# Two gated cross-attention blocks on eight cores: layer 0 scores a second head pair from the projections, tokens are laid four to a partition, bulk loads move behind the stack transfers

## Chip, cores and metric

The kernel runs on all eight cores of one Trainium2 chip. Each core computes one of eight batch entries by itself; weights are copied to all. The metric is the time of one execution in device microseconds (us), that of the slowest core.

## What is computed

Two flamingo-style blocks over x (512 tokens of 256 features) with a context of 512 rows, all in f32 with 16 heads of 16. The kernel calls the three attentions layers 0, 1 and 2 (layers 0 and 2 are cross attention; layer 1, self attention, is part of the first feed-forward, ahead of its mixture of experts).

```python
def attention(q, k, v, Wq, bq, Wk, bk, Wv, bv, Wo, bo, mask=None):   # heads h, queries l, keys p
    scores = einsum('hld,hpd->hlp', heads(q @ Wq.T + bq), heads(k @ Wk.T + bk)) / 4
    if mask is not None: scores = where(mask, scores, -1e8)
    return merge(softmax(scores) @ heads(v @ Wv.T + bv)) @ Wo.T + bo

x = x + tanh(g_xattn[0]) * attention(layernorm(x), ctx, ctx, ..., mask)         # layer 0
h = layernorm(x)                                                                # first feed-forward
h = h + attention(rms(h) * ln1, ...)                                            # layer 1, no biases
h = h + moe(rms(h) * ln2)              # 8 experts, top 2, silu(x w1) * (x w3), then w2
x = x + tanh(g_ffn[0]) * h
x = x + tanh(g_xattn[1]) * attention(layernorm(x), ctx, ctx, ...)               # layer 2, no mask
x = x + tanh(g_ffn[1]) * lora_moe(x)   # 8 experts of rank 64, top 2, gelu
```

## The kernel before

All matrix products that need f32 precision are made in two rounded parts (high and low) and three products. Engines have hand-written programs of their own, ordered by semaphores: PE (TensorE) multiplies, ScalarE (ACT) and VectorE (DVE) read PSUM, GpSimd (POOL) makes low parts of weights, SyncE's queue (SP) and ACT's queue issue transfers.

**An attention layer.** It starts with the tasks of `before[layer]` in `shared_schedule`: C and T transpose context and normed x, K and Q project them, per chunk of 128 features (4 head pairs). Then come 46 steps. In step i PE scores unit pair i (head pair i // 4, query tile i % 4) for the row maxima: the two sides of a head pair go to two PSUM banks and DVE takes the negated maximum of each (L1345). The first 12 units rotate over four banks, later ones over three (`wait_for_bank`). LAG = 8 steps later PE scores the same pair again with the maxima as extra rows (`score_again`, L846), ACT takes the exponential (L1130), and two steps on PE weighs the values (`weigh`, L894).

**Two ways to score.** `score` (L817) multiplies stacks: rows of high and low parts laid together in `q_stack` and `k_stack` by transfers from SBUF to SBUF (`start_stack`, L368; 12 per chunk, of 128 KB, four of the first chunk on ACT's queue). `score_alone` (L801; in layer 0 with two rows for the mask, L789) takes the first pairs of chunk 0 straight from the projections, in three products per side, with the queries masked to one pair by ACT and DVE (`take_alone`, L1078 and L1359). `DIRECT` says how many pairs of a layer do so; each pair is four steps. After that PE needs the stacks.

**Around it.** Between steps PE runs the tasks of `during[layer]`: V (value tiles, L678), N (maxima transposed to rows, L692, then sent to the stack by `start_max`, L375), and in layer 0 the tasks B, which multiply the value bias into the output weights (L686) so that POOL can make one gated bias row (`gate_bias`, `gate_wo`). V, N of pairs 0 to 3, and B share PSUM bank 7, and each waits until the one before it has been read. `LATE` moves DVE's low part of K and Q chunk 1 behind steps 1 and 3 of layer 0. `keep_clock` (L852) puts matmuls on the identity with no use but to keep PE busy: a count of 1 is two instructions.

**SP's queue** runs in order. Before: first constants, mask, ctx; when ctx is there, the value weights, the second part of the constants (biases, 512 KB) and three output weights (256 KB each); then, after DVE's row fill, four transfers of rows; then the stacks of chunks 0 and 1, each when its part is ready; then the maxima of pairs 1 to 7 (`load_max`). ACT's queue carries x, the K and Q weights, four stack transfers and the maxima of pair 0.

## Time and profile before

| | us |
|---|---|
| median of 3 runs | 446.12 |
| lowest, highest | 442.56, 460.57 |
| the profiled execution | 441.35 |
| its span (slowest core, core 6) | 439.5 |
| its fastest core (core 5) | 427.1 |

The windows view gives busy time, PEclk and the share and rate of the transfers for chosen stretches; the timeline gives instructions in order of time, those in a row on one line merged and counted (x), with the idle time before them and what ended it in brackets.

### The profile page before, as it was taken

How to read it: one execution, taken by the hardware profiler on the slowest of the kernel's cores; microseconds unless marked ns; L12 is line 12 of the kernel's file. 1: busy time of each engine (PE TensorE's matmuls, PEld its weight loads, DVE VectorE, ACT ScalarE, POOL GpSimd, SP SyncE). 2: the span in 40 equal slices, each digit the busy share in tenths (PEclk: the TensorE clock that was granted, in tenths of full speed). 3: DMA queues.
4: the chain of work that ended last, by engine and by line, in shares of the span. 5: the costliest groups of instructions: out<-in, count | busy, mean ns of one | idle time of the engine just before them, and what ended most of it. 6: DMA issues, size and time to landing. Idle time of an engine off the chain costs nothing.

```text
span 439.5 us, 7258 instructions; the slowest of 8 cores (427.1 to 439.5 us)
## 1 busy us (share of the span) xinstructions
PE 416.3 (95%) x2728; PEld 277.5 (63%) x2728; DVE 287.6 (65%) x548; ACT 203.1 (46%) x381; POOL 125.7 (29%) x145
## 2 busy tenths in 40 slices
PE   3969899999999999999999999999999989999996
PEld 3835333336865343577888888888889553434965
DVE  3674655832687895256977777777776788962445
ACT  1511555783425888564533233233210428886242
POOL 2502522200401320235546536446230026000002
PEclk9886655999999999999999999999999999999999
DMA  6681100021053100190012412400204210000001
GB/s 158 193 202 55 50 26 1 3 79 75 17 193 104 51 3 3 53 367 11 3 39 105 143 28 116 145 1 1 95 6 145 100 46 4 3 3 0 1 0 51
DMA packets 11671, 29.48 MB, mean 67 GB/s; under 512 B 1748, under 2 KB 3924, under 8 KB 10612
## 3 DMA queue, kind: packets, MB, share of 16 engines
q1 hardware_dynamic: 9432, 24.27, 16.9%
q10 hardware_dynamic: 2204, 4.74, 3.5%
q8 instruction: 22, 0.36, 0.3%
q14 instruction: 13, 0.11, 0.1%
HBM read 18.52 MB, written 0.52 MB: 43 GB/s over the span
## 4 chain that ended last, share of the span: by engine, by line
PE 88%; DVE 4%; DMA 3%; ACT 2%; issue 1%; POOL 1%; SPq 0%; DVEq 0%; ACTq 0%
PE ps L914 20%; PE ps L894 13%; PE ps L931 11%; PE ps L846 8%; PE ps L817 8%; PE ps L852 5%; PE ps L666 4%; PE ps L801 3%; PE ps L678 3%; DMA h_res<-in_ctx 2%; DVE neg_max L1345 2%; PE ps L698 1%; PE ps L865 1%; PE ps L650 1%; PE ps L709 1%; PE ps L874 1%
## 5 line engine op out<-in xcount | busy, mean ns | idle before, releaser
L1345 DVE TENSOR_REDUCE neg_max<-ps 128x1 f32<-128x512 f32 x192 | 123.2, 686 | 38.7 <-PE ps L817 32.3
L1130 ACT ACTIVATE probs<-ps 128x512 f32<-128x512 f32 x192 | 104.1, 599 | 39.5 <-PE ps L846 39.0
L894 PE MATMUL ps<-probs,v_aug 128*32 128x256 f32 x768 | 67.5, 426 | 0.0
L1164 ACT ACTIVATE o_t<-ps 128x512 f32<-128x512 f32 x32 | 19.1, 598 | 81.3 <-PE ps L914 81.3
L846 PE MATMUL ps<-stacks 50*128 50x512 f32 (+1 forms) x192 | 47.7, 491 | 2.3 <-ACT probs L1130 2.3
L914 PE MATMUL ps<-x_part,stacks 128*128 128x512 f32 x192 | 46.6, 392 | 0.0
L914 PE MATMUL ps<-x_part,odd_space 128*128 128x512 f32 x192 | 46.5, 391 | 0.0
L817 PE MATMUL ps<-stacks 48*128 48x512 f32 (+1 forms) x152 | 42.1, 550 | 4.4 <-DMA stacks<-qk_part 4.0
L564 POOL CAST max_parts<-neg_max 128x8 fp32r<-128x8 f32 x24 | 4.6, 191 | 134.7 <-DVE neg_max L1345 134.7
L852 PE MATMUL ps<-consts 128*128 128x128 f32 x260 | 38.6, 292 | 3.9 <-DMA consts<-in_consts 3.2
L817 PEld LDWEIGHTS ps<-stacks 48*128 48x128 f32 (+1 forms) x152 | 15.9, 204 | 39.1 <-DVE neg_max L1345 31.7
L852 PEld LDWEIGHTS ps<-consts 128*128 128x128 f32 x260 | 34.9, 203 | 8.4 <-DMA consts<-in_consts 3.2
L914 PEld LDWEIGHTS ps<-x_part,stacks 128*128 128x128 f32 x192 | 35.1, 188 | 7.2 <-ACT x_part L1032 0.2
L914 PEld LDWEIGHTS ps<-x_part,odd_space 128*128 128x128 f32 x192 | 35.1, 188 | 6.7
L894 PEld LDWEIGHTS ps<-probs,v_aug 128*32 128x32 f32 x768 | 15.6, 112 | 29.8 <-issue 19.4
L846 PEld LDWEIGHTS ps<-stacks 50*128 50x128 f32 (+1 forms) x192 | 20.1, 202 | 17.8 <-ACT probs L1130 7.9
L931 PEld LDWEIGHTS ps<-stacks,qk_part 128*128 128x128 f32 x192 | 25.1, 191 | 1.6 <-POOL qk_part L605 0.4
L931 PE MATMUL ps<-stacks,qk_part 128*128 128x256 f32 x192 | 25.6, 283 | 0.0
L931 PE MATMUL ps<-odd_space,odd_hid 128*128 128x256 f32 x128 | 25.1, 282 | 0.0
L931 PEld LDWEIGHTS ps<-odd_space,odd_hid 128*128 128x128 f32 x128 | 20.8, 191 | 0.5
L801 PE MATMUL ps<-qk_part,odd_space 64*128 64x512 f32 x120 | 19.3, 426 | 1.0 <-DVE neg_max L1345 0.5
L1412 DVE TENSOR_TENSOR o_raw<-o_t,ps 128x512 f32<-128x512 f32 x16 | 11.0, 688 | 14.0 <-PE ps L914 14.0
(171 smaller groups left out, 578.4 us busy)
## 6 DMA issues: line engine op xcount, KB each, us to landing
stacks<-qk_part SPq DMA_DIRECT2D x68, 128.0 KB, 3.0
probs<-in_exp_w SPq DMA_DIRECT2D x5, 1536.0 KB, 7.7
raw<-in_exp_w SPq DMA_DIRECT2D x2, 1536.0 KB, 8.1
w_raw<-in_att_w ACTq DMA_DIRECT2D x8, 256.0 KB, 2.7
raw<-in_exp_w ACTq DMA_DIRECT2D x1, 1536.0 KB, 6.4
raw<-in_lora_w SPq DMA_DIRECT2D x2, 512.0 KB, 3.9
wo<-in_att_w SPq DMA_DIRECT2D x3, 256.0 KB, 4.8
stacks<-gates_t SPq DMA_DIRECT2D x42, 4.0 KB
```

The lines of the kernel that those rows point to most:

```text
L666: last = pe.matmul(out, w_part[wp][:, m, c, tile(i)], data[ap][:, c, :], start=(n, c) == (0, 0), stop=(n, c) == (K_PIECES - 1, NC - 1))
L678: last = pe.matmul(out[:, t * D:t * D + D], data[ap][:, c, tile(tiles * i + t)], w_part[wp][:, 2, c, :], start=n == 0, stop=n == 5)
L801: last = pe.matmul(banks[side], q_alone[at, pair, qp, t * P:t * P + P], qk_part[at, 1, kp, 0, :], start=n == 0 and not MASKED_LAYER[layer] ...
L817: pe.matmul(ps[:, M_BANK[SIDES * i + side], :], q_stack[at, pair, t * P:t * P + P], k_stack[at, pair, :], start=True, stop=True).then_inc( ...
L846: pe.matmul(ps[:, E_BANK[SIDES * i + side], :], k_stack[at, pair, kt * P:kt * P + P], q_stack[at, pair, :], start=True, stop=True).then_in ...
L852: pe.matmul(ps[:, bank, 0:P], ident, ident, start=True, stop=True)
L894: last = pe.matmul(ps[at:at + VW, PV_BANKS[pair // 2], cols], v_aug[:, kt, SIDES * pair + side, :], probs[:, (NT * pair + kt) % PROBS, sid ...
L914: last = pe.matmul(dst[:, f % 2, :], part(e, wp, which)[:, c * FF + f * P:c * FF + f * P + P], x_part[ap][:, c, :], start=k == 0, stop=k == 5)
L931: last = pe.matmul(ps_y[:, t % 2, 0:D], hid_part[e % 2][ap][:, f, t * P:t * P + P], part(e, wp, 2)[:, f * D:f * D + D], start=k == 0, stop ...
L1130: act.activation(probs[:, slot, side, :], ps[:, E_BANK[SIDES * e + side], :], ACT.Exp, scale=SCALE).then_inc(exped, 1)
L1164: act.activation(silu[:, f % 2, :], ps_g[:, f % 2, :], ACT.Silu).then_inc(silu_made, 1)
L1345: dve.tensor_reduce(neg_max[:, pair % 2, side, t:t + 1], ps[:, M_BANK[SIDES * i + side], :], AX.X, ALU.max, negate=True).then_inc(maxed, 1)
```

## The change

- Layer 0 scores two head pairs straight from the projections (`DIRECT` 1 to 2): steps 4 to 7 too. DVE and ACT make a second masked pair of queries for it.
- x, ctx and the output go four neighbouring tokens to a partition, so that a partition reads one run of 4 KB where it read four of 1 KB. The mask is permuted to match on the host.
- ctx is loaded ahead of the mask; DVE norms x before it fills the mask rows.
- The bias constants and output weights leave the place ahead of the stacks. Layer 0's go behind its last stack transfer, the rest behind the maxima of pair 2.
- V tiles run at steps 4 to 7 of layer 0 (3 to 6 before) and 4, 6, 8 and 9 of layer 1 (3, 4, 6 and 7); `weigh` waits for each value tile by itself. Of the two B tasks one runs at step 9 of layer 0, the other first in layer 1. POOL's gating moves accordingly.
- `keep_clock`: 4 to 2 ahead of T, 18 to 14 ahead of layer 1; in steps 8 and 9, 3 and 2 to 3 and 1 (layer 0), 1 and 1 (layer 1), 3 and 3 (layer 2), now on bank 5 and ahead of the step's waits.

```diff
...
-V_AT = {0: (3, 4, 5, 6), 1: (3, 4, 6, 7)}
-B_AT = (6, 7)
-DIRECT = (1, 2, 2)
+V_AT = {0: (4, 5, 6, 7), 1: (4, 6, 8, 9)}
+B_AT = 9
+DIRECT = (2, 2, 2)
...
 E_BACK = [min((b for b in range(1, e + 1) if E_BANK[e - b] == E_BANK[e]), default=None) for e in range(UNITS)]
-WARM = (18, 0, 18)
+WARM = (14, 0, 18)
...
 WARM_CLOSING = 2
-WARM_AT_FIRST = {"C": 7, "T": 4, "K": 1}
-NO_WEIGHING = [LAG, LAG + 1]
+WARM_AT_FIRST = {"C": 7, "T": 2, "K": 1}
+WARM_NO_WEIGHING = ((3, 1), (1, 1), (3, 3))
...
                ("wg", NC * E1), ("g", 4), ("bg", 1), ("iota", 8), ("pair_pick", max(DIRECT)), ("fill_levels", 2), ("fold", E0),
-               ("bv", 2 * NC * P), ("bo", 2 * D)]
+               ("bv0", NC * P), ("bo0", D), ("bv1", NC * P), ("bo1", D)]
...
     CONST_COLS += _width
-CONST_FIRST = CONST_AT["bv"]
+CONST_FIRST = CONST_AT["bv0"]
+CONST_SECOND = CONST_AT["bv1"]
...
         0: [("C", 0, 6), ("C", 1, 7), ("T", 0, 0), ("T", 1, 1), ("K", 0, 2), ("Q", 0, 4), ("K", 1, 7), ("Q", 1, 6)],
-        1: [("T", 0, 6), ("T", 1, 7), ("Q", 0, 0), ("K", 0, 3), ("Q", 1, 4)],
+        1: [("B", 1, 3), ("T", 0, 6), ("T", 1, 7), ("Q", 0, 0), ("K", 0, 3), ("Q", 1, 4)],
...
         if layer == 0:
-            for i in range(2):
-                at.setdefault(B_AT[i], []).append(("B", i))
+            at.setdefault(B_AT, []).append(("B", 0))
...
     gate_weights = [const(n).rearrange("p (c e) -> p c e", c=NC) for n in ("gate_w", "wg")]
-    bv_rep = const("bv").rearrange("p (l c t) -> p l c t", l=2, c=NC)
-    bo_row = const("bo").rearrange("p (l d) -> p l d", l=2)
+    bv_rep = [const(f"bv{i}").rearrange("p (c t) -> p c t", c=NC) for i in range(2)]
+    bo_row = [const(f"bo{i}") for i in range(2)]
...
-    const_loaded, rest_loaded, ctx_loaded, x_loaded, mask_loaded, wo_loaded, lora_loaded = sems(
-        "const_loaded rest_loaded ctx_loaded x_loaded mask_loaded wo_loaded lora_loaded")
+    const_loaded, ctx_loaded, x_loaded, mask_loaded, lora_loaded = sems(
+        "const_loaded ctx_loaded x_loaded mask_loaded lora_loaded")
+    bias_loaded = sems("first_bias_loaded second_bias_loaded")
+    wo_loaded = sems("first_wo_loaded other_wo_loaded")
...
     def tiles_of(dram):
-        return dram.rearrange("(t p) d -> p t d", p=P)
+        return dram.rearrange("(p t) d -> p t d", p=P)
...
         sp.dma_start(consts[:, 0:CONST_FIRST], ins["consts"][:, 0:CONST_FIRST]).then_inc(const_loaded, 16)
+        sp.dma_start(c_in[:, :, :], tiles_of(ins["ctx"])).then_inc(ctx_loaded, 16)
         sp.dma_start(mask_b[:, :], ins["mask"]).then_inc(mask_loaded, 16)
-        sp.dma_start(c_in[:, :, :], tiles_of(ins["ctx"])).then_inc(ctx_loaded, 16)
...
                 start_weights(sp, 0, "V")
-                sp.dma_start(consts[:, CONST_FIRST:], ins["consts"][:, CONST_FIRST:]).then_inc(rest_loaded, 16)
-                for n in range(LAYERS):
-                    sp.dma_start(wo[:, n], ins["att_w"][n, 3]).then_inc(wo_loaded, 16)
...
                     load_stack(0, 0, c)
+                sp.dma_start(consts[:, CONST_FIRST:CONST_SECOND], ins["consts"][:, CONST_FIRST:CONST_SECOND]
+                             ).then_inc(bias_loaded[0], 16)
+                sp.dma_start(wo[:, 0], ins["att_w"][0, 3]).then_inc(wo_loaded[0], 16)
...
                 load_max(layer, i)
+                if (layer, i) == (0, 2):
+                    sp.dma_start(consts[:, CONST_SECOND:], ins["consts"][:, CONST_SECOND:]).then_inc(bias_loaded[1], 16)
+                    for n in (1, 2):
+                        sp.dma_start(wo[:, n], ins["att_w"][n, 3]).then_inc(wo_loaded[1], 16)
...
         def gate_bias(i):
-            pool.wait_ge(x_act, x_act_of((0, "B", i)))
-            pool.tensor_tensor(gated_bias[:, i, :], gated_bias[:, i, :], bo_row[:, i, :], ALU.add).then_inc(bias_made, 1)
+            pool.wait_ge(x_act, x_act_of((i, "B", i)))
+            pool.wait_ge(bias_loaded[i], 16)
+            pool.tensor_tensor(gated_bias[:, i, :], gated_bias[:, i, :], bo_row[i], ALU.add).then_inc(bias_made, 1)
...
         pool.wait_ge(gate_made, 1)
-        pool.wait_ge(rest_loaded, 16)
...
             split_max(0, i)
-            if i in (0, 1):
-                gate_bias(i)
-                gate_wo(2 * i)
+            if i == 1:
+                gate_bias(0)
+            if i == 6:
+                gate_wo(0)
...
             split_max(1, i)
+            if i == 0:
+                gate_bias(1)
+            if i == 1:
+                gate_wo(2)
...
-                pe.wait_ge(rest_loaded, 16)
-                pe.wait_ge(wo_loaded, 16 * LAYERS)
+                pe.wait_ge(bias_loaded[i], 16)
+                pe.wait_ge(wo_loaded[i], 16 * (i + 1))
                 for c in range(NC):
-                    last = pe.matmul(out[:, 0:D], bv_rep[:, i, c, :], wo[:, 2 * i, c, :], start=c == 0, stop=c == NC - 1)
+                    last = pe.matmul(out[:, 0:D], bv_rep[i][:, c, :], wo[:, 2 * i, c, :], start=c == 0, stop=c == NC - 1)
...
             pair, kt = i // NT, i % NT
+            if i < len(WARM_NO_WEIGHING[layer]):
+                keep_clock(WARM_NO_WEIGHING[layer][i])
...
                 pe.wait_ge(exped, UNITS * layer + max(backs))
-            if i + LAG in NO_WEIGHING:
-                keep_clock(3 if i == 0 else 2, E_BANK[SIDES * i])
...
             pe.wait_ge(exped, UNITS * layer + SIDES * (NT * pair + kt + 1))
+            if pair == 0:
+                pe.wait_ge(x_act, x_act_of((layer, "V", kt // V_TILES[layer])))
...
                 if pair == 0:
-                    pe.wait_ge(x_act, x_act_of((layer, "V", LAST_V[layer])))
...
             if layer == 0:
+                norm(0, x_res, lambda t: dve.wait_ge(x_loaded, 16))
...
                                   ALU.mult, ALU.add).then_inc(fill_made, 1)
-                norm(0, x_res, lambda t: dve.wait_ge(x_loaded, 16))
...
     put("pair_pick", (np.arange(P)[:, None] % CP == np.arange(max(DIRECT))).astype(np.float32))
-    put("bv", np.concatenate([np.repeat(cols(a[f"L{n}_xattn_bv"]), P, axis=1) for n in range(2)], axis=1))
-    put("bo", np.concatenate([rows(a[f"L{n}_xattn_bo"]) for n in range(2)], axis=1))
+    for n in range(2):
+        put(f"bv{n}", np.repeat(cols(a[f"L{n}_xattn_bv"]), P, axis=1))
+        put(f"bo{n}", rows(a[f"L{n}_xattn_bo"]))
...
     own = [{"x": np.ascontiguousarray(a["x"][b]), "ctx": np.ascontiguousarray(a["ctx_1024"][b]),
-            "mask": np.ascontiguousarray(np.broadcast_to(a["mask_BxS2_bf1"][b], (P, S)))} for b in range(CORES)]
+            "mask": np.ascontiguousarray(np.broadcast_to(a["mask_BxS2_bf1"][b].reshape(P, NT).T.reshape(1, S), (P, S)))} for b in range(CORES)]
```

## Rows read from the trace of the kernel before

**Rows 1.** Cores view: span and mean granted clock of two cores.

```profile
core 6: 439.5 us, clock 0.950
...
core 7: 433.0 us, clock 0.979
```

**Rows 2.** Chain of waits, core 6: start us, us, what.

```profile
25.40 5.14 DMA stacks<-qk_part
```

**Rows 3.** Timeline, core 7: start us, us, engine, line, operation, count, [idle before, releaser].

```profile
23.40 2.61 DVE L1345 TENSOR_REDUCE neg_max<-ps 128x1 f32<-128x512 f32 x4 [1.96 <-PE ps L801]
...
27.39 0.98 PE L678 MATMUL ps<-w_part,c_part 128*128 128x256 f32 x6
...
34.46 0.80 PE L817 MATMUL ps<-stacks 50*128 50x512 f32 x2 [6.09 <-DMA stacks<-qk_part]
...
47.02 0.50 PE L817 MATMUL ps<-stacks 50*128 50x512 f32 x2
...
48.84 0.60 ACT L1130 ACTIVATE probs<-ps 128x512 f32<-128x512 f32 x1 [1.33 <-PE ps L846]
```

**Rows 4.** Timeline, core 6.

```profile
3.24 3.35 PE L852 MATMUL ps<-consts 128*128 128x128 f32 x14 [3.24 <-DMA consts<-in_consts]
...
10.28 1.94 PE L645 MATMUL ps<-consts,h_res 128*128 128x128 f32 x8 [3.68 <-DMA h_res<-in_ctx]
...
19.20 0.49 DVE L1359 TENSOR_SCALAR odd_space<-qk_part,consts 128x512 fp32r<-128x512 f32 x1
...
20.23 0.49 PE L789 MATMUL ps<-fill_rows,one_rows 2*128 2x512 f32 x2
...
21.54 0.49 PE L789 MATMUL ps<-fill_rows,one_rows 2*128 2x512 f32 x2
...
21.65 2.61 DVE L1345 TENSOR_REDUCE neg_max<-ps 128x1 f32<-128x512 f32 x4 [1.96 <-PE ps L801]
...
24.17 0.74 DVE L1250 SCALAR_TENSOR_TENSOR probs<-ps,consts,mask_b 128x512 f32<-128x512 f32 x1
...
26.22 2.48 DVE L1345 TENSOR_REDUCE neg_max<-ps 128x1 f32<-128x512 f32 x4
...
41.34 1.13 PE L686 MATMUL ps<-wo,consts 128*128 128x256 f32 x4
...
44.23 0.60 ACT L1130 ACTIVATE probs<-ps 128x512 f32<-128x512 f32 x1 [1.34 <-PE ps L846]
```

**Rows 5.** Windows, core 6, then core 4 (348 on): us, engines' busy, PEclk, DMA share, GB/s.

```profile
26.60:30.50 3.90, 0.02 (x1) 0.00 (x0) 2.76 (x5) 0.38 (x1) 0.40 (x2) 0.99 0.75 187
...
31.00:40.00 9.00, 8.17 (x28) 5.72 (x27) 3.87 (x6) 1.42 (x4) 0.00 (x0) 0.50 0.39 113
...
48.00:78.00 30.00, 30.00 (x164) 9.57 (x159) 16.52 (x26) 15.48 (x32) 6.84 (x13) 0.50 0.06 19
...
348.00:352.00 4.00, 3.21 (x21) 1.95 (x19) 3.07 (x6) 1.85 (x5) 0.40 (x2) 1.00 0.00 0
...
352.40:355.20 2.80, 2.80 (x22) 0.90 (x20) 1.26 (x3) 1.48 (x4) 0.00 (x0) 0.50 0.01 1
```

**Rows 6.** DMA, core 6, 5.5:9.5 and 11.6:13.5; core 7, line 368 (ns min/median/max).

```profile
DMA packets 679, 0.82 MB, mean 205 GB/s; under 512 B 42, under 2 KB 509, under 8 KB 679
...
DMA packets 250, 0.71 MB, mean 376 GB/s; under 512 B 16, under 2 KB 16, under 8 KB 250
...
L368 SPq DMA_DIRECT2D stacks<-qk_part x20: 546/586/1766, 20.1 to 35.4; - x20
...
DMA to landing us min/median/max: 3.5/4.8/7.8
```

**Rows 7.** Timeline, core 6, from layer 0 into layer 1.

```profile
109.79 4.18 PE L852 MATMUL ps<-consts 128*128 128x128 f32 x36
...
113.09 1.38 DVE L1227 TENSOR_SCALAR x_norm<-x_res,mean_var,small 128x256 f32<-128x256 f32 x4
...
136.97 0.71 PE L852 MATMUL ps<-consts 128*128 128x128 f32 x4 [0.31 <-ACT probs L1130]
```

## Prediction

> **What bounds the kernel now.** I read the cores first [rows 1]: the slowest sets the time, 439.5 us on core 6, whereas core 7 needs 433.0 us. Next the chain of waits: its longest piece in the opening, 5.14 us from 25.40 us on, is the wait for the stacks [rows 2]; most of the rest is work of TensorE (PE). The timelines of cores 7 and 6 [rows 3, 4] show the opening of layer 0. PE waits for the context rows until 10.28 us on core 6. The maxima of step 0 begin at R = 23.40 us on core 7 (21.65 on core 6). PE scores four steps straight from the projections and then stands still for 6.09 us on core 7, until the twelve stack transfers of chunk 0 have landed. The first exponential comes only at R + 25.44 (48.84 − 23.40) on core 7 and R + 22.58 (44.23 − 21.65) on core 6.
>
> The windows by stretch [rows 5] show what follows such a standstill: in 26.6 to 30.5 us PE of core 6 worked 0.02 of 3.9 us at granted clock 0.99, then the clock was 0.50 (the 1.2 GHz level) through 31 to 40. After some microseconds at full clock it was 0.50 once more from 48 to 78, with PE busy 30.00 of 30 us: there the lower clock is pure loss. That second spell, not other work, makes core 6 slowest. Layer 2 shows a mild form: with PE busy 3.21 of 4 us on core 4, without any long standstill, the clock was 0.50 in the next 2.8 us and full again afterwards.
>
> **The change, part by part.** The sum is made on core 7, the slowest of those without a second spell, because cores with one fall back behind it if the spell goes.
>
> *Front.* x and ctx become four-token runs of 4 KB instead of 1 KB, and ctx goes ahead of the mask on SP's queue. What has to land before C0: constants 98.5 KB, x and ctx 512 KB each, the K and Q weights 2 × 256 KB, the mask. In 5.5 to 9.5 us, mostly 1 KB runs, core 6 moved 205 GB/s; in 11.6 to 13.5 us, with 2 and 4 KB runs, 376 GB/s [rows 6]. The 0.82 MB of the first window would need 2.2 us at the second rate instead of 4.0: 1.8 us. The mask's 64 KB at 205 GB/s are 0.3 us, and 0.3 us more I give for x's own part before 5.5 us. I take 2.4 us. Bounds: 0.3 (order alone) and 3.7, as C0 cannot start before its seven clock keepers end at 6.59 us, and it starts at 10.28 [rows 4]. The two fewer keepers ahead of T cost or bring nothing: K0 waits for POOL's low weights, which come behind the same C copies. If that cover went they would be worth 0.9 us (four instructions of the fourteen that took 3.35 us [rows 4]). Moving the row fill behind the norm falls in a place where DVE waits for ctx to make C's low parts; SP's row transfers, which wait for the fill, used to queue behind the bulk issues anyway.
>
> The Trainium skill, "DMA: Bandwidth & Descriptors", section Specifications, puts the smallest transfer for line rate at 512 B; by that rule 1 KB runs were already full size and the front would give only the 0.3 us of order. The two rates above do not agree with it.
>
> *Steps 4 to 7 straight from the projections.* PE no longer waits for stacks there. What is late next is DVE. From R: step 0 1.30 us, the new low part of the second pair 0.49, step 1 1.30, the key chunk 1 block 2.05 (24.17 to 26.22, ScalarE's round trip in it), steps 2 and 3 2.48 [rows 3, 4]. Step 4 needs the banks of step 2, so it starts at R + 6.4, about 2 us after step 3 ended on PE. Then PE is dense: four straight steps of 1.31 (20.23 to 21.54), four value tiles of 0.98 [rows 3], and by estimate 0.7 for the transposed maxima and the waits on the bank that they share with the tiles: 9.9. Step 8's score (0.50), three keepers (0.70) and by estimate 0.5 from the second score to the exponential bring it to R + 18.0. On core 7 that is 25.4 − 18.0 = 7.4 us sooner. That holds at full clock; the gap at step 4 is half to a third of the standstills before which the clock fell.
>
> Are stacks in time for step 8, at R + 16.3? SP's stack issues take 0.59 us each when nothing holds them and 1.77 at worst, landing 3.5 to 7.8 us after issue [rows 6]. Without the 1.25 MB of bulk ahead, chunk 0 is issued by about R + 1 and landed by R + 6 to 9: hidden with over 7 us to spare. The bias constants and first output weights now follow the last chunk 1 stack. Query chunk 1's low part is ready at R + 8.4 (DVE again), six stack issues may still be queued, so the bulk is issued near R + 12.5 and lands by R + 16 to 20; the bias product asks for it at about R + 19. I take no stall; up to 2 us is a rival. Behind it on SP wait only the later maxima, first needed after N1. The other 768 KB go behind the maxima of pair 2 and are wanted one layer later.
>
> *Bias products.* The two used to run in steps 6 and 7, inside the stretch already counted away. One returns at step 9: 1.13 us of PE for its four matmuls [rows 4], less one keeper (0.23) and by estimate 0.4 us of waits for exponentials that it fills: +0.5. The other stands ahead of layer 1 with four keepers fewer: 18 keepers took 4.18 us, 14 take 3.25 and the product 1.13, while T waits for the norm ending near 114.5 us [rows 7]: nothing, or +1.1 if the norm came sooner. POOL's gating leaves the path of the pair 1 maxima.
>
> *Layers 1 and 2.* Two value tiles leave steps 3 and 7 of layer 1 for 8 and 9, where PE waits 0.31 us for an exponential; keepers fall from five to two and precede that wait. Three keepers of 0.23 and the filled wait give 1.0 us [rows 7]; bounds 0 and 1.9 (both tiles hidden). Layer 2 gets one keeper more, ahead of a wait like that one: nothing, between −0.3 and +0.3.
>
> **Sum.** 433.0 − 2.4 − 7.4 + 0.5 − 1.0 = 422.7 us of span. Core 6 would lose 4.6 in its opening (22.6 − 18.0), 2.4 + 0.5 elsewhere, and its second spell, 11.1 (from the first exponential to the end it needs 439.5 − 44.2 = 395.3 us, core 7 433.0 − 48.8 = 384.2): 420.9, so core 7 sets the end. The profiled run took 441.35 us, 1.85 more than its span: 424.6 us. That run lies 1% under the median of 446.12 and just under the fastest (442.56); I make no further allowance, since what differs between runs of this kind, the spells, is what the sum removes.
>
> **Rivals.**
> 1. *Wider runs land no sooner.* For: the two windows of rows 6 differ in more than run length, the earlier one carries two queues at once on every core, the later one queue. Against: it moved little more than half as much per microsecond. The front gives 0.3, so 2.1 less: 426.7 us. 17%.
> 2. *The gap at step 4 still drops the clock for the opening*, as on core 6 before [rows 5]. For: layer 2 fell after mild idling. Against: dense straight steps and tiles follow. The 11.1 us of PE from step 4 to step 8 grow by 0.6 of themselves (a stack score pair takes 0.80 us at the lower level and 0.50 at the higher [rows 3]): +6.7, 431.3 us. 11%.
> 3. *Not faster: that fall lasts into the head loop*, as core 6's second spell did, on any one core. Added to rival 2, that spell's 11.1: 442.4 us. It decides if the clock is not back when PE enters step 10, because from there the loop is PE-bound and kept the low level for 30 us. For: that spell is what sets core 6 apart [rows 1, 5]. Against: value tiles and the bias product now run densely ahead of it. 7%.
> 4. *The bulk behind the stacks is late for step 9*, PE stands in the bias product: +2, 426.6 us. 10%.
>
> My forecast has 55%: its own range is 421 to 427. A range of 420 to 432 holds it and rivals 1, 2 and 4 with room for the front's bounds; rival 3 lies above it. About 2% is what a measurement of this kernel can tell from no change. All but rival 3 and mishaps of its size end below 437: faster 0.90, same 0.08, slower 0.02.
>
> **What would show it.** C0 on PE at 8 instead of 10.3 us; the first stack score of layer 0 in step 8 with no wait on a stack transfer; a PE gap of 2 us before step 4 and granted clock 1.00 from there to step 12; first exponential near R + 18; no wait before the step 9 bias product; spans of all cores within 419 to 423. Wrong would be a clock of 0.50 anywhere from 28 to 60 us, C0 still near 10 us, or PE waiting in the bias product.

## The result, and the profile after

The changed kernel takes 430.06 us (median of 4 executions, 429.50 to 431.75), beside 444.52 us for the kernel before on the same chip (442.56 to 460.57): a ratio of 0.969 with a 95% interval of 0.960 to 0.977. The time lies inside the range of 420 to 432, but 5.5 us above the 424.6 of the forecast and 1.2 below the 431.3 of rival 2. Executions over 1.5% above the fastest of their kernel, or with one half of the cores longer at a lower clock, are left out of the ratios, while a median with its lowest and highest holds them; spans, clocks and rows are those of one profiled execution.

Cores view after: span and mean granted clock. They answer to [rows 1].

```profile
core 0: 428.4 us, clock 0.972
...
core 3: 422.4 us, clock 0.988
...
core 7: 423.9 us, clock 0.988
```

Timeline of core 7 after, columns as in [rows 3]. Lines of the code have moved by about a dozen: scores from the projections are L800 and L812, value tiles L689, stack scores L828, the bias product L697, maxima L1357, exponentials L1142, weighing L906.

```profile
9.67 1.91 PE L656 MATMUL ps<-consts,h_res 128*128 128x128 f32 x8
...
20.88 1.29 DVE L1357 TENSOR_REDUCE neg_max<-ps 128x1 f32<-128x512 f32 x2 [1.92 <-PE ps L812]
...
24.24 0.96 PE L812 MATMUL ps<-qk_part,odd_space 64*128 64x512 f32 x6
...
27.05 0.50 PE L800 MATMUL ps<-fill_rows,one_rows 2*128 2x512 f32 x2 [1.85 <-DVE neg_max L1357]
...
28.38 1.56 PE L689 MATMUL ps<-w_part,c_part 128*128 128x256 f32 x6
...
30.59 1.65 PE L812 MATMUL ps<-qk_part,odd_space 64*128 64x512 f32 x6
...
40.79 0.50 PE L828 MATMUL ps<-stacks 50*128 50x512 f32 x2
...
42.62 0.60 ACT L1142 ACTIVATE probs<-ps 128x512 f32<-128x512 f32 x1 [1.37 <-PE ps L857]
...
43.89 1.13 PE L697 MATMUL ps<-wo,consts 128*128 128x256 f32 x4
...
45.62 0.64 PE L906 MATMUL ps<-probs,v_aug 128*32 128x256 f32 x8
```

R, the start of the maxima of step 0, moved from 23.40 to 20.88. The first stack score, now in step 8, starts without a wait for a transfer, and so does the bias product of step 9. The wait of 6.09 us in front of step 4 [rows 3] has become one of 1.85 us. But the first exponential comes at R + 21.74 (42.62 − 20.88), not R + 18.0. The windows of the same core say why (columns as in [rows 5]):

```profile
20.00:25.00 5.00, 4.74 (x30) 2.36 (x30) 3.54 (x6) 0.55 (x2) 0.00 (x0) 1.00 0.78 199
25.00:27.00 2.00, 0.20 (x2) 0.00 (x0) 1.89 (x4) 1.26 (x3) 0.00 (x0) 1.00 0.91 206
28.00:38.00 10.00, 9.64 (x38) 6.17 (x37) 4.45 (x8) 1.03 (x3) 0.39 (x2) 0.53 0.79 202
39.00:80.00 41.00, 40.44 (x345) 17.14 (x343) 32.39 (x51) 32.36 (x65) 13.66 (x24) 1.00 0.14 41
```

PE is all but idle from 25 to 27, still at full clock; then it is busy 9.64 of 10 us at 0.53. The three products of a score pair take 1.65 us there instead of 0.96. All eight cores show this fall: on 3, 4 and 7 it ends after 10 to 11 us, on 1, 2, 5 and 6 after 17, on core 0 only at 50 us. Core 0 therefore has its first exponential at R + 25.45 and the longest span. From 51 us on every core has full clock until the end of the kernel is near; the second spell that set core 6 before [rows 5] is gone.

For all kernels below I use three numbers per core, each the mean over the cores named: R; E, the time from R to the first exponential; and the rest, from there to the end of the span. Before: R 22.78, E 24.66, rest 382.5 on cores without a later fall of the clock (1 and 3). After: R 19.89, E 23.58, rest 381.29 without core 0.

### The profile page after: what moved, and what is told of

It is laid out like the page before. It is cut to its first block, busy times and chain, and to the rows that moved or that the text cites. A ratio compares the mean times of both kernels' runs of the same rounds, so it can differ in the third digit from the quotient of the medians.

```text
span 428.4 us, 7284 instructions; the slowest of 8 cores (422.4 to 428.4 us)
## 1 busy us (share of the span) xinstructions
PE 410.0 (96%) x2734; PEld 276.9 (65%) x2734; DVE 287.5 (67%) x549; ACT 203.2 (47%) x382; POOL 125.5 (29%) x145
## 4 chain that ended last, share of the span: by engine, by line
PE 88%; DVE 6%; DMA 2%; ACT 2%; issue 2%; POOL 0%; SPq 0%; DVEq 0%; POOLq 0%; ACTq 0%
PE ps L926 21%; PE ps L906 12%; PE ps L943 11%; PE ps L857 8%; PE ps L828 8%; PE ps L863 5%; PE ps L812 4%; PE ps L677 4%; DVE neg_max L1357 3%; PE ps L689 3%; DMA h_res<-in_ctx 2%; PE ps L709 2%; PE ps L876 1%; PE ps L720 1%; PE ps L885 1%
## 5 line engine op out<-in xcount | busy, mean ns | idle before, releaser
L1357 DVE TENSOR_REDUCE neg_max<-ps 128x1 f32<-128x512 f32 x192 | 123.0, 686 | 30.6 <-PE ps L828 15.5
L1142 ACT ACTIVATE probs<-ps 128x512 f32<-128x512 f32 x192 | 104.1, 599 | 31.9 <-PE ps L857 31.5
L906 PE MATMUL ps<-probs,v_aug 128*32 128x256 f32 x768 | 61.3, 391 | 0.0
L857 PE MATMUL ps<-stacks 50*128 50x512 f32 (+1 forms) x192 | 45.2, 464 | 1.3 <-ACT probs L1142 1.3
L863 PE MATMUL ps<-consts 128*128 128x128 f32 x242 | 36.7, 294 | 5.7 <-DMA consts<-in_consts 5.7
L863 PEld LDWEIGHTS ps<-consts 128*128 128x128 f32 x242 | 32.9, 204 | 10.1 <-DMA consts<-in_consts 5.7
L828 PE MATMUL ps<-stacks 48*128 48x512 f32 (+1 forms) x144 | 36.6, 503 | 1.8 <-DVE neg_max L1357 1.5
L828 PEld LDWEIGHTS ps<-stacks 48*128 48x128 f32 (+1 forms) x144 | 13.9, 188 | 31.2 <-DVE neg_max L1357 26.9
L906 PEld LDWEIGHTS ps<-probs,v_aug 128*32 128x32 f32 x768 | 15.1, 108 | 25.7 <-issue 14.0
L857 PEld LDWEIGHTS ps<-stacks 50*128 50x128 f32 (+1 forms) x192 | 18.7, 186 | 16.1 <-ACT probs L1142 5.9
L812 PE MATMUL ps<-qk_part,odd_space 64*128 64x512 f32 x144 | 25.6, 467 | 1.4 <-DVE neg_max L1357 0.8
```

Of the source, the lines that this page charges most:

```text
L812: last = pe.matmul(banks[side], q_alone[at, pair, qp, t * P:t * P + P], qk_part[at, 1, kp, 0, :], start=n == 0 and not MASKED_LAYER[layer] ...
L828: pe.matmul(ps[:, M_BANK[SIDES * i + side], :], q_stack[at, pair, t * P:t * P + P], k_stack[at, pair, :], start=True, stop=True).then_inc( ...
L857: pe.matmul(ps[:, E_BANK[SIDES * i + side], :], k_stack[at, pair, kt * P:kt * P + P], q_stack[at, pair, :], start=True, stop=True).then_in ...
L863: pe.matmul(ps[:, bank, 0:P], ident, ident, start=True, stop=True)
L906: last = pe.matmul(ps[at:at + VW, PV_BANKS[pair // 2], cols], v_aug[:, kt, SIDES * pair + side, :], probs[:, (NT * pair + kt) % PROBS, sid ...
L1142: act.activation(probs[:, slot, side, :], ps[:, E_BANK[SIDES * e + side], :], ACT.Exp, scale=SCALE).then_inc(exped, 1)
```

## Experiments

**Theory A**: the opening has the speed of PE, and the standstill in front of step 4 costs twice, by itself and by the clock that falls after it. **Theory B or D**: what the change does by itself (fewer waits, straight scores) is its gain, the clock follows or matters little. **Theory C** is about the front: the runs of 4 KB bring R forward. Theory E is about layer 1.

**1. Fill the gap.** Eight `keep_clock` matmuls ahead of step 4, nothing else:

```diff
+                if layer == 0 and i == NT:
+                    keep_clock(8)
                 if i < NT * DIRECT[layer]:
                     score_alone(layer, i)
```

> The changed kernel with eight keepers on PE ahead of step 4 of layer 0, where PE stands still for 1.85 us on core 0. Theory A (the standstill is what the clock falls after): granted clock 1.00 from step 0 to step 12 on most cores, R to first exponential 18.0 to 19 us instead of 21.7 to 25.5, spans 417 to 421, time about 424 us (0.955 of the kernel before). Theory B (the straight steps themselves are what it falls after, whatever PE does between them): the clock is 0.50 again from about 27 us on all cores, R to first exponential 21.7 us or more, time 430 us as the changed kernel.

Measured: 422.14 us (422.07 to 445.74, 4 executions), ratio to the kernel before 0.941 (0.935 to 0.946). Cores, timeline and windows of core 7:

```profile
core 0: 420.1 us, clock 1.000
core 1: 417.2 us, clock 1.000
...
core 7: 417.9 us, clock 1.000
```

```profile
23.02 2.05 PE L865 MATMUL ps<-consts 128*128 128x128 f32 x16
...
25.00 0.50 PE L802 MATMUL ps<-fill_rows,one_rows 2*128 2x512 f32 x2
...
34.70 0.49 PE L830 MATMUL ps<-stacks 50*128 50x512 f32 x2
...
36.52 0.60 ACT L1144 ACTIVATE probs<-ps 128x512 f32<-128x512 f32 x1 [1.36 <-PE ps L859]
```

```profile
25.00:28.00 3.00, 3.00 (x19) 1.93 (x20) 2.93 (x5) 0.39 (x1) 0.40 (x2) 1.00 0.68 194
28.00:38.00 10.00, 9.46 (x59) 5.89 (x56) 6.39 (x10) 2.90 (x8) 0.39 (x2) 1.00 0.60 175
```

Step 4 begins as late after step 3 as in the changed kernel (1.9 us); only the idle time is filled. The clock stays at 1.00, and E is 17.60 to 17.99 on the eight cores, mean 17.76. This is theory A. R (19.91) and the rest (381.30) are those of the changed kernel, so the 5.8 us between 23.58 and 17.76 are the clock.

**2. Half the filling**: `keep_clock(4)` in place of 8.

> The changed kernel with 4 filling matmuls ahead of step 4 (about 1.0 us) instead of 8 (2.05 us), which leaves an idle time of 0.7 to 1.0 us there. Theory A with the idle times seen so far (0.88 us in the second layer passed without a fall on nearly all cores, 1.16 us in the one-pair run was followed by one, 1.85 us by one on every core): the clock stays at 1.0 on most cores, first exponential near R+17.3 to R+17.9, 421.5 to 424. Rival (any idle time in the opening lowers it): low on most cores from 26 us, first exponential R+21 or later, 428 to 431.

Measured: 422.29 us (421.85 to 447.60, 5 executions), E 17.68, clock 1.00 on all cores. Timeline of core 0:

```profile
22.77 1.16 PE L865 MATMUL ps<-consts 128*128 128x128 f32 x8
24.71 0.50 PE L802 MATMUL ps<-fill_rows,one_rows 2*128 2x512 f32 x2 [0.78 <-DVE neg_max L1359]
```

An idle time of 0.78 us is not followed by a fall on any core of this execution.

**3. Move the work that makes the gap.** DVE's block for key chunk 1 is what holds up the maxima of steps 2 and 3; it goes behind step 3, query chunk 1's behind step 5:

```diff
-LATE = ({("K", 1): 1, ("Q", 1): 3}, ...
+LATE = ({("K", 1): 3, ("Q", 1): 5}, ...
```

and ACT copies the second masked pair right behind its stack transfers.

> The changed kernel with the key chunk 1 block on DVE moved from behind step 1 to behind step 3, query chunk 1's low part from step 3 to step 5, and ScalarE's copy for the second pair made right after that for the first. PE has no standstill ahead of step 4 and no work is added. Theory A: granted clock 1.00 through the opening, R to first exponential about 17 us, time about 423 us (0.95 of before), or up to 1.5 us more if the bias product at step 9 waits for the bulk that now comes later. Theory B: clock 0.50 from about 27 us, R to first exponential 21 us or more, time 429 to 430 us.

Measured: 429.80 us (427.11 to 441.99), ratio 0.955 (0.948 to 0.962), E 21.1 to 22.8. Timeline and windows of core 0:

```profile
27.97 0.96 PE L812 MATMUL ps<-qk_part,odd_space 64*128 64x512 f32 x6
31.11 0.37 PE L703 MATMUL ps<-consts,max_parts 128*16 128x128 f32 x1 [2.18 <-issue]
31.84 1.65 PE L689 MATMUL ps<-w_part,c_part 128*128 128x256 f32 x6 [0.35 <-ACT gates_t L1058]
```

```profile
28.00:31.00 3.00, 0.93 (x8) 0.45 (x6) 3.00 (x5) 0.08 (x1) 0.00 (x0) 1.00 0.51 176
32.00:37.00 5.00, 5.00 (x20) 3.60 (x20) 1.18 (x2) 0.38 (x1) 0.00 (x0) 0.50 0.65 193
```

I had expected the gap to be gone; it only moved. The max product of pair 0 waits for a count of DVE's reads that runs through the tasks in their order, and query chunk 1's low part counts among them, though it stands in another bank (6, not 7); on core 0 it now ended only at 31.00 us. After 2.18 us of idle the clock is 0.50, with another instruction behind another cause: a standstill in this second place is followed by the fall too.

**4. The same with both blocks behind step 3**: `LATE = ({("K", 1): 3, ("Q", 1): 3}, ...`.

> The changed kernel with no filling: the low parts of the first layer's key chunk 1 and of query chunk 1 are both made after step 3 instead of after steps 1 and 3, and ScalarE copies the second pair right behind its stack transfers. In the run that put query chunk 1 at step 5, TensorE's standstill only moved, from step 4 to the max product of pair 0, which waits for that low part. Theory A (any standstill of TensorE of about 2 us in the opening lowers the clock, whatever its place): the standstill is removed or cut into pieces under 1.2 us each on the undisturbed cores, clock 1.0 through the opening, first exponential R+17.3 to R+18.5, 421 to 424. If a standstill over 1.5 us shows anywhere before the first exponential, the clock falls after it and the time is 428 to 431.

E is 16.45 to 16.59 on all cores, 1.2 us shorter than with filling, as theory A has it, and six cores have spans of 417.1 to 419.8. The best executions took 421.77 and 421.96 us, but the median of 12 is 432.96 (421.77 to 451.70), above the 421 to 424 expected; the ratio, over four of them, is 0.976 (0.967 to 0.985). Timeline (core 5, then core 7), and windows of the same two:

```profile
39.13 1.10 PE L697 MATMUL ps<-wo,consts 128*128 128x256 f32 x4 [1.41 <-DMA wo<-in_att_w]
...
39.48 1.10 PE L697 MATMUL ps<-wo,consts 128*128 128x256 f32 x4 [1.27 <-DMA wo<-in_att_w]
```

```profile
41.00:80.00 39.00, 39.00 (x210) 12.52 (x208) 21.77 (x34) 20.50 (x40) 10.67 (x17) 0.50 0.12 36
...
41.00:80.00 39.00, 38.63 (x341) 15.10 (x338) 29.86 (x49) 32.77 (x64) 13.29 (x22) 1.00 0.13 42
```

Here rival 4 appears: the opening is now so quick that the bias product waits 0.76 to 1.41 us for the output weights, which takes back 0.7 of the 1.2 us on the six cores (3.68 us from first exponential to first weighing, against 3.00). After 1.41 us core 5 fell, right at the entry of the head loop, and stayed at 0.50 for 40 us; after 1.27 us core 7 did not (it fell later, in layer 1). This is rival 3's mechanism on one core.

**5. Filling in the kernel before**: `keep_clock(22)` ahead of step 4, nothing of the change.

> The kernel before, with nothing of the change, but 22 unneeded transposes' worth of matmuls (0.256 us each at full clock in the run that filled step 4 of the changed kernel: 2.05 us for 8) ahead of step 4, where its TensorE waits 3.0 to 6.1 us for the stacks. Theory A (the standstill ahead of step 4 is what lowers the clock of the opening, and of the head loop after it): no granted clock under 1.0 between 25 and 80 us, first exponential near R+20 instead of R+21.5 to 26.6, rest after it 381 to 382.5 instead of 382 to 395, so spans near 424 and a time near 426: most of what the change brought is had without it. Theory D (the gain of the change lies in what it does, straight scores and wider runs, and the clock is secondary): 435 or more.

Measured: 437.21 us (430.35 to 441.50, 10 executions), ratio 0.992 (0.982 to 1.002). Theory A's 426 is missed; the time is in theory D's range, and each of the two is right in part. Timeline of core 7, then two rows of core 0:

```profile
27.95 5.07 PE L854 MATMUL ps<-consts 128*128 128x128 f32 x44
33.52 0.49 PE L819 MATMUL ps<-stacks 50*128 50x512 f32 x2 [0.50 <-DMA stacks<-qk_part]
...
38.93 1.13 PE L686 MATMUL ps<-wo,consts 128*128 128x256 f32 x4 [0.47 <-ACT v_aug L1043]
...
40.54 1.13 PE L686 MATMUL ps<-wo,consts 128*128 128x256 f32 x4
```

The opening does what theory A says: E is 20.74 on the six cores without a fall inside it (0, 1, 3, 4, 5, 7), and core 5, with no fall at all, ends at 426.9 us, core 7 at 427.0. But cores 0, 1 and 3 fell for 10 to 14 us from 46 to 48 us on, behind two waits of 0.73 and 0.45 us in steps 9 and 10, and end at 430.3 to 434.5 us; core 5 has the same two waits and kept the clock. So filling takes core 7 from 433.0 to 427.0 us, but the slowest of eight still takes 434.5, as long as there are further thin places in which any of them can fall. The changed kernel has its bias product and other fillers in those steps; that this is what spares it there is argued, no run moved it alone.

With both kernels filled the change itself is still worth 7.4 us: 2.9 of R (22.80 to 19.91), 3.0 of E (20.74 to 17.76) and 1.5 of the rest (382.8 on cores 5 and 7 to 381.3), of which 0.9 lies behind PE's last instruction (experiment 6). That part is as theory D has it.

**6. One straight pair, unfilled and filled.** `DIRECT = (1, 2, 2)`; then the same with `keep_clock(20)` ahead of step 4.

> The changed kernel with one head pair straight from the projections in layer 0, as before; all else of the change stays. PE waits at step 4 for the stacks of chunk 0, which should now land near R + 8 (eight issues on SP's queue from about R - 2.3, the last landing 3.5 to 5 us later). Theory A and B alike: the clock falls in that standstill of 3 to 4 us, but stack scores are cheaper at the lower clock (0.8 us instead of 2.3 a step): R to first exponential 20 to 21 us, 1.5 to 4 us less than in the changed kernel. If this is so, the second straight pair costs time as long as the clock falls: 427 us. If the second pair is what gained the time, R to first exponential is 25 us or more and the time 432 us or more.

> The changed kernel with one straight pair in the first layer (stack needed at step 4) and 20 filling matmuls (5.1 us) ahead of that step, in place of two straight pairs and 8. It prices the second straight pair at full clock. My sum before the run priced steps 4 to 7 straight at 7.4 us. Theory A: at full clock throughout both ways the first exponential comes near R+18.5 here and R+17.8 with two pairs, so 422 to 424: the second pair by itself is worth 0 to 2 us, the rest of the 7.4 us is clock. Theory D: 428 or more, as the stack wait of 4 to 6 us is lost outright.

Unfilled: 439.52 us (432.00 to 445.97), a wait for stacks of 4.2 to 6.0 us, E 19.4 to 23.2, and falls into the head loop, to 89 us on core 2. The mean of E is 21.3, 2.3 less than with two pairs: as expected, the second pair costs time in the opening as long as the clock falls there. The time of 427 was missed, because of the falls that went on into the head loop. Filled: 446.20 us (436.23 to 450.58) as a whole, set by core 4 (441.4 us in the profiled execution); the other seven cores end at 418.7 to 421.9 us. So theory A's 422 to 424 was missed as a time, through core 4, and comes out on the other cores. Timeline of core 4, then core 6, and the windows of the two:

```profile
34.92 1.28 PE L689 MATMUL ps<-w_part,c_part 128*128 128x256 f32 x6 [1.16 <-ACT v_aug L1055]
...
34.18 0.96 PE L689 MATMUL ps<-w_part,c_part 128*128 128x256 f32 x6 [1.04 <-ACT v_aug L1055]
```

```profile
36.00:45.00 9.00, 9.00 (x30) 5.75 (x29) 3.87 (x6) 3.08 (x7) 0.39 (x2) 0.50 0.18 60
...
36.00:45.00 9.00, 8.82 (x65) 4.47 (x63) 7.21 (x12) 6.20 (x13) 2.94 (x8) 1.00 0.29 92
```

On the five cores that kept the clock (0, 1, 2, 5, 6) E is 18.07, against 17.76 with two pairs: the second pair is worth 0.3 us of the opening. That is what is left of the wait for stacks behind the filling (0.63, 0.92 and 0.26 us on cores 0, 1 and 5); on 2 and 6, which had none, E is 17.70 and 17.80. A stack score is shorter than a straight one (0.50 us instead of 1.31), and gives back most of the wait.

The rest is 0.9 longer too (382.2 against 381.3), but not in the attention: to PE's last instruction it is 378.3 against 378.4, and from there to the end 3.85 against 2.93. By the traces an 8 KB packet of the instruction queue comes 1.7 us before the end here, among the last writes of the output, and about 3 us before the end in experiment 1, ahead of them; that it holds up the end, and why it moved, is not shown.

What else lies between the 20.74 of experiment 5 and this 18.07 is 2.7 us. The filling is 0.3 longer there (5.07 us against 4.73), and the two bias products that stood in steps 6 and 7 hold PE for 1.06 us each with a wait of 0.47: 2.6. That they account for most of it is an inference from the rows of experiment 5; no run moved them alone.

**7. The layout.** The old order of tokens (1 KB runs) and the mask unpermuted, all else as changed; then with step 4 filled.

```diff
-        return dram.rearrange("(p t) d -> p t d", p=P)
+        return dram.rearrange("(t p) d -> p t d", p=P)
```

> The changed kernel with the old token layout (four 1 KB runs per partition instead of one of 4 KB for x, ctx and the output); the order of loads, ctx ahead of the mask and the norm ahead of the fill stay. Theory C (run length makes the front faster): C0 starts 1 to 2 us later than in the changed kernel (8.4 to 9.7 us there, 10.1 to 11.4 before), R 1.5 to 2 us later, time about 432 us. Theory D (order alone): C0 within 0.3 us of the changed kernel, time 430 us.

> The changed kernel with step 4 filled by 8 matmuls, and the old layout of the tokens (1 KB runs, the mask in its old order). It prices the layout without the falls of the clock that spoiled the run with the old layout alone. Theory C (wider runs bring the front forward by about 1.9 us and nothing else): R near 21.7 on the mean of the cores instead of 19.8, first exponential still R+17.8, rest 381 to 382, time 424 against 422.1 for the filled kernel. Rival (the layout costs or brings more further on, at the output's store or in the clock): 427 or more, or 422.

Unfilled: 442.44 us (430.01 to 444.98), ratio 0.960 (0.951 to 0.969); R 21.83, but the falls differ from core to core (none in the opening of core 5, to 73 us on core 6), so it can't be read for the layout. Filled: 424.23 us (423.82 to 424.52), the 424 expected. R is 21.82 against 19.91, E the same (17.73), the rest 381.90 against 381.30. So the runs of 4 KB are worth 1.9 us of the front, as theory C says. The 0.6 of the rest lies behind PE's last instruction (3.5 us to the end against 2.9), at the output's store; what holds it up there is not shown.

The remaining 1.0 of R (22.78 to 21.82) belongs to the order on SP's queue and what else moved in the front: C0 starts 0.5 us earlier (10.87 to 10.38 on the mean), the other half comes between C0 and R.

How the runs do it is not as I had thought. Transfers on core 6 in 4.5 to 8 us, for the changed kernel, then for this one:

```profile
DMA packets 364, 0.75 MB, mean 215 GB/s; under 512 B 33, under 2 KB 109, under 8 KB 364
```

```profile
DMA packets 663, 0.81 MB, mean 232 GB/s; under 512 B 32, under 2 KB 481, under 8 KB 663
```

The rate is no higher with long runs: on the mean of the eight cores it is 231 and 238 GB/s. What changes is which transfer is served. Issues in the first 14 us of core 7, the last number being us from issue to landing; the changed kernel, then this one:

```profile
h_res<-in_ctx SPq DMA_DIRECT2D x1, 512.0 KB, 8.2
...
consts<-in_consts SPq DMA_DIRECT2D x1, 98.5 KB, 5.8
```

```profile
h_res<-in_ctx SPq DMA_DIRECT2D x1, 512.0 KB, 9.2
...
consts<-in_consts SPq DMA_DIRECT2D x1, 98.5 KB, 3.5
```

The context lands 1.0 us sooner, the constants 2.3 us later; on the mean of the eight cores it is 1.4 us each (context at 8.88 instead of 10.25 us, constants at 5.25 instead of 3.89). On core 7 after, C0 no longer waits for the context but for the clock keepers behind the late constants, which end where C0 begins; on the other seven it starts 0.13 to 0.14 us after the context. The Trainium skill, "DMA: Bandwidth & Descriptors", section Queues, rings and completion order, says that an engine takes turns between the queues that have work, a packet at a time; x's longer packets on ACT's queue would then hold back the constants on SP's. The landing times agree with that, but no run here takes it apart. With the other rule of the Trainium skill on that page (section Specifications, the smallest transfer for line rate) the two rates above agree: 1 KB runs move no fewer bytes per microsecond than 4 KB runs, against what I had concluded from [rows 6], where the two windows differed in more than the runs. The 0.3 us that I had worked out from that rule for the front is not what came: 1.9 us came with the rate unchanged.

**8. Bulk ahead of the stacks again**, with step 4 filled: the bias constants and output weights back in their old place on SP's queue.

> The changed kernel with step 4 filled, and the bulk loads (bias constants of both layers, the output weights of all three) back ahead of the stack transfers, where they were. Theory A: the stacks are needed only at R+15.8, so the order no longer matters unless the bulk delays the last of them by more than 3 us: first stack score still without a wait for stacks, 421.5 to 422.7, as the filled kernel. Rival (the move is a part of the gain): a wait for stacks of 1 to 4 us ahead of step 8, 423 to 426.

Measured: 423.48 us (422.13 to 428.75), no wait for stacks ahead of step 8 on any core, E 17.70. Seven spans are 417.4 to 420.0; core 5 fell from 116 to 123 us and took 421.2. The median lies in the rival's range of 423 to 426, but through such falls of single cores (each of the three slower executions has one) and not through the wait that the rival names; the execution without one took 422.13. With two straight pairs at full clock the move of the bulk is worth nothing measurable.

**9. Layer 1's value tiles** back at steps 3, 4, 6 and 7, with step 4 of layer 0 filled.

> The changed kernel with step 4 filled by 8 matmuls and the second layer's value tiles back at steps 3, 4, 6 and 7 instead of 4, 6, 8 and 9. It prices the term that the prediction took at 1.0 us. Theory E (VectorE's maxima pace the second layer's opening, so the place of the tiles is hidden): first weighing of the second layer 0 to 0.4 us later against the first exponential of the first layer, 422 to 422.6. Prediction's term: 1.0 us later, 423.1.

On the six cores without a fall the rest is 380.65 to 381.08, mean 380.78, against 381.30: the tiles' new place costs 0.5 us where I had credited 1.0 to the tiles and the keepers together. Both expectations missed the sign. From the first maxima of layer 1 to its first weighing the kernel before takes 17.50 us, the changed one 17.27 and this one 16.86: the tiles cost 0.4 there, and what else changed in that stretch, the fewer keepers among it, gave 0.6. As a whole it took 436.88 us (421.49 to 440.15), because single cores fell in layer 1. Timeline and windows of core 5:

```profile
116.73 0.50 PE L830 MATMUL ps<-stacks 48*128 48x512 f32 x2 [0.33 <-DVE neg_max L1359]
...
118.84 0.50 PE L859 MATMUL ps<-stacks 50*128 50x512 f32 x2 [0.33 <-ACT probs L1144]
119.27 0.94 PE L908 MATMUL ps<-probs,v_aug 128*32 128x256 f32 x8
```

```profile
114.00:119.00 5.00, 4.34 (x25) 2.51 (x23) 4.31 (x7) 2.45 (x6) 1.93 (x3) 1.00 0.58 152
120.00:155.00 35.00, 35.00 (x190) 11.17 (x186) 19.31 (x30) 18.15 (x37) 7.03 (x14) 0.50 0.05 17
```

No idle time ahead of this fall is longer than 0.33 us. Cores 0, 2, 3, 4, 6 and 7 have the same thin steps and kept the clock. So theory A is too narrow as I had put it: falls come without a standstill too. The Trainium skill, "TensorE: Matmul & The Clock Gate", section A second HAM failure mode: psum-queue depth-cycling, tells of a kernel whose clock swings because of small idle times between groups of matmuls. The row agrees in that small waits stand ahead of the fall; that they brought it about is not shown, as six cores had the same waits.

**10. Filling also in layer 1**: eight `keep_clock` matmuls ahead of step 4 of layer 0 and three ahead of step 8 of layer 1, where PE waits 0.88 us for the maxima.

> The changed kernel with 8 filling matmuls ahead of step 4 of the first layer and 3 (0.77 us) ahead of step 8 of the second, where TensorE waits 0.88 us for the maxima; one core of the run with the bulk ahead fell there (115 to 122 us, 2.7 us lost). Theory A: the wait is filled at no cost, the undisturbed time stays at 422.0 to 422.6, and fewer executions lie above it. Rival (the filling delays step 8): 422.8 to 423.5 in all of them.

Measured: 422.48 us; six of seven executions lie between 421.70 and 422.61, and the seventh took 461.69, with cores 4 to 7 at a clock of 0.84 to 0.90. Ratio 0.974 (0.971 to 0.977) to the kernel before, whose median on this chip was 440.67. The filling costs nothing; that it saves falls in layer 1 is not shown, as experiment 1 had none there. Experiments 1, 2 and 10 take 422.1 to 422.5 us beside the 430.06 of the changed kernel, and their cores end at 417.2 to 420.5 us beside 422.4 to 428.4. Their ratios to the kernel before on their own chips, 0.941, 0.973 and 0.974 beside 0.969, do not show this, since the kernel before went as low as 432.47 us on the chip of the last two.

## Why the prediction was right and where it was wrong

**The step that failed** is "That holds at full clock; the gap at step 4 is half to a third of the standstills before which the clock fell". I took the clock to be safe since the gap was shorter than the standstills that I had read (3.9 and 6.1 us on cores 6 and 7). The gap was forecast well, about 2 us, and came out as 1.85; after it all eight cores fell. That is rival 2, to which I had given 11%, with its place, its signature in the windows, and nearly its time (431.3; 430.06 measured). The time lies in the stated range only because the range was drawn to hold that rival; my own range of 421 to 427 missed it. Rival 2 was priced at +6.7; the eight cores show +5.8 on the mean, +4.0 on core 7 and +7.7 on core 0. The trace of before had two hints: layer 2's fall without any long standstill [rows 5], which I read and discounted, and core 5, where the clock had fallen after a wait of only 2.97 us and which the prediction does not weigh.

**The opening at full clock came as summed.** With the gap filled the first exponential is at R + 17.76; the forecast was R + 18.0. The spans are 417.2 to 420.1, below the 419 to 423 forecast, since the front and the rest gave more than I had summed.

**What the 7.4 us consist of was wrong.** I put them down to the stack wait that goes. Core 7 had E 25.44 before; filled, with nothing else changed, it has 21.05. Of these 4.4 us 3.7 lie between the start of step 4 and the exponential (14.38 us before, 10.68 filled) and are clock; in the other 0.7 the stacks landed sooner after R (step 4 at R + 11.06 and R + 10.37). The three or so from there to 17.76 are mostly the bias products moved away, by the inference of experiment 6, and 0.3 us at most the second pair.

**Front**, −2.4 on core 7: −2.52 measured (23.40 to 20.88), −2.9 on the mean. The size was nearly right, its reasons were not: the longer runs gave 1.9 us without a higher rate, and the order and the rest of the change gave 1.0 where I had 0.3 for the order. C0 came at 9.1 us on the mean of the cores, not at 8. Rival 1 is excluded by experiment 7.

**Bulk.** No wait ahead of the bias product, as forecast; rival 4 did not happen in the changed kernel. Its margin at full clock is small: in experiment 4 the weights land at R + 18.2 to 18.9, in experiment 1 at R + 16.5 to 18.2, where the product asks for them at R + 18.9 to 19.3; in the changed kernel it asks at R + 23.0 (43.89 − 20.88), only because the clock has fallen.

**Bias product**, +0.5: from first exponential to first weighing core 7 takes 3.00 us (45.62 − 42.62). By the timeline of before it took 2.91, so +0.1.

**Layer 1**, −1.0: its opening gave 0.2 (17.50 to 17.27 us, experiment 9), as the tiles' move has the other sign. That mistake is covered up in the total by others: core 7's rest fell by 2.9 us (384.16 to 381.28) where I had summed −0.5. The fall near 353 us that core 7 had in layer 2 before is absent, which is 1.5 us against cores 1 and 3 that had none, and from PE's last instruction to the end it takes 2.81 us instead of 4.07.

On core 7 the errors were +3.7 for E and −2.4 for the rest: 423.9 us of span against 422.7, so that its being near is luck. In the profiled execution the end is set by core 0, where the clock came back last, and not by core 7.

**Rival 3** did not occur in the changed kernel except as a hint on core 0 (low until 50 us, into the head loop). In experiments 4 and 6 single cores did fall for the head loop.

## What to carry to other kernels

When a change shortens a wait of TensorE, ask not only what is left of the wait but whether what is left still costs the clock of the stretch behind it, and price both at once: here 1.85 us of idle cost 5.8 us. Filling the gap with idle work is one line and settles the question on the chip. To learn what an edit is worth, measure it with the gaps filled in both versions; unfilled, the falls of the clock drowned the layout (1.9 us in the front) and turned the sign of the second pair in the opening (2.3 us lost there, 0.3 at most won with the gap filled).

## What was not expected of the hardware

Idle times in front of a fall and without one, in these runs: 1.85 us (changed kernel) and 2.15 to 2.19 (experiment 3) were followed by a fall on every core, 0.78 (experiment 2) on none; 0.87 and 0.88 in layer 1 were followed by one on core 7 of experiment 4 and core 5 of experiment 8 and on no core of experiment 1; 1.04, 1.06 and 1.27 were not followed by one while 1.16 and 1.41 were, and so were 0.81 and 0.87 on cores 3 and 7 of the filled run of experiment 6; and two waits of 0.33 us between short matmuls were followed by one on some cores and not on others. So the length of the idle time alone does not decide. Once low, the clock stayed there for as little as 3 us (those cores 3 and 7) and as much as 68 us (core 7 of experiment 4, from 117 to 185 us) of a PE that was 100% busy, and how long differed between cores that ran the same instructions. What decides that is open: no run here separates the cores.
